# A decoder kernel's late attention: the value sums of a quarter moved ahead of its third product for the maxima and its second pair of scores

**Profile.** How to read it: one execution, slowest core, us unless ns; L and a number is a source line. 1 busy time by engine, 2 the same in 40 slices (tenths; PEclk the granted TensorE clock), 3 DMA queues, 4 the chain that set the end, 5 groups by cost and what they waited for, 6 DMA issues and landing times.

```text
span 933.5 us, 17734 instructions
## 1 busy us (share of the span) xinstructions
PE 795.5 (85%) x7042; PEld 405.9 (43%) x7045; DVE 668.4 (72%) x1513; ACT 547.7 (59%) x797; POOL 339.3 (36%) x422
## 2 busy tenths in 40 slices
PE   2799999998998888899999688878888869999555
PEld 0355555555555545556565323323333323343224
DVE  4877777776555647888888858888888824545697
ACT  3265655565666655544555166767768667668454
POOL 2434344432244554200000024445554640531654
PEclk9999999999999989999999759999999997999857
DMA  9100000001000000000000000000000000000001
GB/s 258 69 2 1 1 1 2 1 1 52 1 2 1 2 1 2 1 1 1 1 1 1 1 1 2 1 1 2 2 2 2 2 1 1 0 1 0 0 1 46
DMA packets 3905, 10.97 MB, mean 12 GB/s; under 512 B 1110, under 2 KB 1622, under 8 KB 3491
## 3 DMA queue, kind: packets, MB, share of 16 engines
q1 hardware_dynamic: 3824, 9.83, 3.3%
HBM read 8.78 MB, written 1.05 MB: 11 GB/s over the span
## 4 chain that ended last, share of the span: by engine, by line
PE 57%; DVE 22%; ACT 10%; issue 5%; POOL 4%; DMA 1%; SPq 0%; POOLq 0%; DVEq 0%; ACTq 0%
PE sum_bank L1672 14%; PE pair_bank L1446 9%; DVE Mneg L1151 9%; PE ring_bank L1446 8%; PE ring_bank L1591 8%; PE sum_bank L1446 5%; PE pair_bank L1623 3%; ACT probs L774 3%; POOL ex L569 2%; DVE stats L1005 2%; PE ring_bank L1681 2%; ACT O L725 2%; PE ring_bank L1606 1%; POOL probs L638 1%; PE pair_bank L1850 1%
## 5 line engine op out<-in xcount | busy, mean ns | idle before, releaser
L1151 DVE TENSOR_REDUCE Mneg<-ring_bank 128x1 f16<-128x512 f32 (+3 forms) x576 | 304.9, 573 | 69.5 <-PE ring_bank L1591 35.8
L774 ACT ACTIVATE probs<-pair_bank 128x1024 f32<-128x1024 f32 (+2 forms) x256 | 240.8, 970 | 84.9 <-PE pair_bank L1627 33.3
L630 POOL TENSOR_TENSOR diag<-probs,seen 128x256 f32<-128x256 f32 x128 | 93.5, 731 | 113.1 <-ACT probs L774 112.7
L584 POOL TENSOR_TENSOR probs<-Kf,c 128x2048 f16<-128x2048 f16 (+1 forms) x32 | 68.9, 2153 | 168.3 <-DVE Kf L1141 108.8
L1591 PE MATMUL ring_bank<-probs,Qr 128*128 128x77 f16 (+4 forms) x512 | 95.6, 253 | 15.0 <-DVE Mneg L1151 9.2
L1591 PE MATMUL ring_bank<-Kf,Qr 32*128 32x512 f16 x256 | 80.2, 407 | 32.4 <-DVE Mneg L1151 22.7
L1672 PE MATMUL sum_bank<-probs,Vone 128*9 128x128 f32 (+4 forms) x1024 | 92.7, 446 | 2.9 <-ACT probs L774 2.2
L538 POOL TENSOR_TENSOR rstd<-rstd,half 128x4 f32<-128x4 f32 x24 | 24.4, 1017 | 183.1 <-DVE rstd L1025 182.8
L832 ACT ACTIVATE probs<-pair_bank 128x512 f32<-128x512 f32 x72 | 42.6, 594 | 59.1 <-PE pair_bank L1446 59.1
L1623 PE MATMUL pair_bank<-Qf,probs 128*128 128x512 f16 (+4 forms) x320 | 74.0, 319 | 0.5 <-ACT probs L774 0.5
L1591 PEld LDWEIGHTS ring_bank<-probs,Qr 128*128 128x128 f16 x512 | 45.5, 98 | 56.2 <-issue 21.1
(11 more groups left out here) (274 smaller groups left out, 1653.8 us busy)
## 6 DMA issues: line engine op xcount, KB each, us to landing
stage<-w_split_dram SPq DMA_DIRECT2D x1, 2304.0 KB, 16.2
w<-w_down_dram SPq DMA_DIRECT2D x1, 1152.0 KB, 5.2
x<-x_in_dram SPq DMA_DIRECT2D x4, 256.0 KB, 4.1
out_dram<-x SPq DMA_DIRECT2D x4, 256.0 KB, 2.1
c<-k_dram SPq DMA_DIRECT2D x1, 641.0 KB, 5.6
diag<-pen_in_dram SPq DMA_DIRECT2D x1, 616.0 KB
w<-penT_in_dram SPq DMA_DIRECT2D x1, 616.0 KB
we<-w_slots_dram SPq DMA_DIRECT2D x1, 576.0 KB, 18.1
```

The source lines that it names most:

```text
L584: nc.gpsimd.tensor_tensor(alone[:, n % NG, :, 0:kw], Kf[:, n % NG, 0:kw].unsqueeze(1).to_broadcast([P, GH, kw]), c16[:, K_HEAD:K_HEAD + GH ...
L630: nc.gpsimd.tensor_tensor(diag[:, u], probs[:, u].rearrange("p (r c) -> p r c", r=2)[:, :, k * P:(k + 1) * P], seen[:].unsqueeze(1).to_bro ...
L774: nc.scalar.activation(probs[:parts, (i * units + u) % slots].rearrange("p (a b) -> p a b", a=2)[:, :, 0:width], pair[:, :, 0:width], ACT. ...
L1151: last_part = nc.vector.tensor_reduce(Mneg[:, i % 2, t:t + tiles, 32 * g + M_ROW], bank[:, c:c + tiles * w].rearrange("p (t k) -> p t k", ...
```

**Timings so far.**

| what | value |
|---|---|
| time, median of 3 runs | 937.64 us (934.11 to 937.92) |
| profiled execution: its time, its span | 935.62 us, 933.5 us |
| busy share of the span: PE, DVE, ACT, POOL | 85%, 72%, 59%, 36% |
| busy in the stretch from 570 to 755 us, all of it late attention: PE, DVE, ACT, POOL | 157.58, 149.26, 133.02, 97.31 of 185.00 us |
| granted TensorE clock in that stretch | 1.00 |

**Task.**

```python
def _L1_attn_ref(content, Wq, Wk, Wv):          # content: one batch, layer-normed
    Q = (content @ Wq).reshape(b, n, HEADS, HEAD_DIM)
    K = (content @ Wk).reshape(b, n, HEADS, HEAD_DIM)
    V = (content @ Wv).reshape(b, n, HEADS, HEAD_DIM)
    scores = jnp.einsum('bqhd,bkhd->bhqk', Q, K) / math.sqrt(HEAD_DIM)
    alpha = jax.nn.softmax(scores, axis=-1)
    causal = jnp.tril(jnp.ones((n, n), dtype=bool))
    alpha = jnp.where(causal, alpha, jnp.zeros((), dtype=alpha.dtype))
    Y = jnp.einsum('bhqk,bkhd->bqhd', alpha, V).reshape(b, n, d)
    return Y
```

**Modification.** For late groups, the stage of value sums of a quarter is issued behind the second product for the maxima and ahead of the third, instead of behind the second pair of scores, the selection of keys and the turn of the maxima. The third product and the second pair of scores follow it. The order within a quarter, with M for a product for the maxima, is before: M, scores A, M, M, scores B, selection or turn, sums of the quarter before, M. It is after: M, scores A, M, sums of the quarter before, M, scores B, selection or turn, M. The new parameter `half` of `sum_values` is not given by any call, so each stage is still issued whole.

```diff
-            def sum_values(n, s):
+            def sum_values(n, s, half=None):
...
-                parts = sum_parts(ph, s)
-                if s == 0:
+                parts = list(enumerate(sum_parts(ph, s)))
+                if half is not None:
+
+                    parts = parts[1:] if half else parts[:1]
+                if s == 0 and not half:
...
-                if ph == "late":
+                if ph == "late" and half != 0:
                     pe.wait_ge(sm["diag_ready"], (n - LATE) * units + 2 * s + 2)
...
-                mm.then_inc(sm["pv_done"], 1)
+                if half != 0:
+                    mm.then_inc(sm["pv_done"], 1)
...
                     scores(n, j, last=1)
                     if m < end:
                         maxima(m, mj, first=1, last=2)
+                    of = n if j else n - 1
+                    done = [] if first and j == 0 else stages_of(group_of(of)[0], (j - 1) % 4)
+                    split = side_by_side and group_of(of)[0] == "late"
+                    if split:
+                        for s in done:
+                            sum_values(of, s)
                     if side_by_side and m < end:
                         maxima(m, mj, first=2, last=3)
                     scores(n, j, first=1)
...
                     if m < end and not side_by_side:
                         maxima(m, mj, first=2, last=3)
 
-                    of = n if j else n - 1
-                    done = [] if first and j == 0 else stages_of(group_of(of)[0], (j - 1) % 4)
-                    for s in done:
-                        sum_values(of, s)
+                    if not split:
+                        for s in done:
+                            sum_values(of, s)
                     if m < end:
                         maxima(m, mj, first=3)
```

More of the change, by code:

```diff
@@ L1660, in sum_values @@
                 pe.wait_ge(sm["s_free"], CREDIT + units_before(n) + 2 * s + 2)
-                if ph == "late":
+                if ph == "late" and half != 0:
                     pe.wait_ge(sm["diag_ready"], (n - LATE) * units + 2 * s + 2)
                 m = C if ph == "cross" else P
-                for e, (weights, k, q0, q1, c) in enumerate(parts):
+                for e, (weights, k, q0, q1, c) in parts:
                     for g in range(GH):
```

**Forecast.** The prediction took a closed loop of 3.84 us to set the pace of late quarters of about 3.46: 0.38 times 63 is 24 us more, so 962 us, from 945 to 978.

**Outcome.** Slower: a run takes 3.4% more time than it did.

The changed kernel takes 969.85 us (median of 4 runs, 966.11 to 972.40) against 936.67 us for the kernel before; the ratio is 1.0344, with a 95% interval from 1.0318 to 1.0369. It is slower by 33 us. The profiled execution took 972.31 us, its span is 970.1 us.

A forecast was written before the change was run, and what follows sets the result against it.

The forecast's parts named there:

- The main cause: Late attention: sums ahead of the second score pair close a loop through exponential and diagonal product; slower, chance 0.86.
- The rival of VectorE's supply: Late stage, posed with the follow-up runs: third product behind the sums starves VectorE; swapped back, 935 to 948 us; no chance given.
- The step that TensorE's waits for VectorE should shrink: Late attention: VectorE empties its banks while TensorE waits for GpSimd; gains nothing while the loop sets the pace.
- The 41 us that the prediction began with: Late attention before the change: TensorE's loss to ring banks that VectorE still holds, read as 41 us.
- the growth of a quarter: Late attention: quarters of about 3.46 us rise to 3.84, 0.38 times 63, 24 us.
- a loop of 3.84 us: Late attention: 0.69 to the exponential, 0.97, 0.08 + 0.73 to the diagonal product's end, sums 1.27, release 0.1.
- first hop, from pair to exponential: Start of the loop in a late quarter: from the start of a pair to its exponential, 0.69 us.
- That the longest of them would not rise: Late attention: quarters already longer than the loop don't rise; no size given.
- what was let cancel: Late attention: long quarters that don't rise against heavy ones that may grow by their own spill; taken to cancel.

**Why the prediction was right, and where a term was off.**

**The main cause stands as forecast.** Ahead of the second pair of scores, the value sums close a loop from one quarter to the next: second pair, its exponential on ScalarE, its diagonal product on GpSimd, the sums, the next second pair. The changed kernel takes 969.85 us against 936.67, and the trace shows the loop's turn as 3.64 us, where a light quarter took 3.25 on average before (a group of four took 13.02 us, and 15.05 after). Counted from second pair to second pair, two of a light group's four turns stand at the loop's 3.64 us (3.18 and 2.70 before), which is 22 us in 16 groups. Three kinds of runs bear the loop out. With the sums left in their new place and only their last products waiting for the diagonal product, the kernel took 944.43 us, so 25 of the 33 us came back, and those two turns were 3.29 and 2.74. With one more product of GpSimd in every turn, which takes 0.69 us of it, the turn rose from 3.64 to 4.32 us and the time to 1036.26. The same added product in the kernel before, where the sums stand behind the second pair, cost 5 us (941.99), since there it falls in a quarter of slack.

**The rival of VectorE's supply fell.** It might have been that the third product for the maxima, held behind the sums, left VectorE without work. With that product put ahead of the sums and the loop left closed, the kernel took 994.02 us, not less; and the 944.43 us above were reached with that product still behind the sums. The step that TensorE's waits for VectorE should shrink did not hold: in the stretch from 570 to 755 us they are 22.4 us in 55 quarters before and 18.7 us in 47 after, about 0.4 us a quarter in both. The waits ahead of the products for the maxima did get fewer, but new ones stand ahead of the selections. The 41 us that the prediction began with adds waits of the weight loads to those of the products that follow them, which are largely the same waits: TensorE's products stood still for only 27.4 us of those 185 us in all.

**The step that was mis-sized is the growth of a quarter.** The prediction set a loop of 3.84 us against a mean quarter of 3.46 and got 0.38 us for 63 quarters, 24 us, so 962 us; measured were 33 us, within the range of 945 to 978. Both terms were too high. The loop is 3.64: its first hop, from pair to exponential, had been read as 0.69 us from a quarter's first pair, at a place where ScalarE was still writing queries (its operation L750 began at 644.62 and lasts 0.69 us), and where ScalarE stands ready it is 0.47. And 3.46 was a mean over light and heavy quarters. A loop sets a floor under each quarter, so it has to be held against the light ones: from second pair to second pair a light group's four were 3.23, 3.18, 2.70 and 3.90, and after the change they are 3.81, 3.64, 3.64 and 3.95, a growth of 0.51 each on average, 32 us over 64. That the longest of them would not rise is as the prediction had it.

**Of what was let cancel, some of each side was seen.** Some heavy quarters gave time back, where the prediction had them only stand or grow: from stage to stage, one with projections fell from 4.56 to 3.77 us. The reading that its work now fills time in which TensorE waits was not tried. Others grew, from 4.46 to 5.29 and from 4.89 to 5.52 us. The other side was paid in part by the clock. The profiled execution has a granted clock of 1.00 from 570 to 755 us before and of 0.97 after, and six intervals of the late stage, of 4.3 to 5.4 us at a granted clock of 0.50 to 0.71, stand where others in the same place took 3.6 to 4.0, some 7 us together. At the start of the stage half of that came back, since the first three intervals, at a granted clock of 0.50 to 0.70 before, took 17.45 us before and 14.06 after. Two more intervals, of 4.83 and 4.64 us where 3.81 is usual, are at a granted clock of 1.00 and 0.99. In the first of them GpSimd is still at the statistics of a normalisation until 641.36 us, its diagonal products come behind that, and the sums wait for them:

```profile
641.54 2.20 POOL L630 TENSOR_TENSOR diag<-probs,seen 128x256 f32<-128x256 f32 x3
...
643.10 0.41 PE L1675 MATMUL sum_bank<-probs,only_sum 128*9 128x128 f32 x8 [1.12 <-POOL diag L630]
```

So other work on GpSimd is in the loop too. No such cost was in the prediction, nor one of the clock.

**What the two parts of the change cost.** With the old order in the first quarter of each group the kernel took 962.97 us, with the new order in that quarter alone 941.76. So the three consecutive quarters carry 26 of the 33 us, and one quarter alone about 5: a loop that is closed in one quarter and open in the next only moves one stage forward (the interval behind it rose to 3.85 us, the one ahead of it fell to 2.69).

**What stays open.** With the diagonal products read last, 7 us of the 33 remain. In a light group they lie in the turn from the first quarter's second pair to the next one's: 3.81 us in this kernel and in the changed one, 3.23 in the kernel before, which is 9 us in 16 groups. The loop through GpSimd doesn't hold this turn, since it is as long with the loop opened. ScalarE's copy of the sum bank is not its cause either: moved earlier as well, it left the turn at 3.79 us and the time at 942.76. TensorE waits there for a ring bank that ScalarE still reads its keys from, 0.56 us in the changed kernel and 0.71 with the copy moved, and no such wait of its products is seen in the kernel before from 570 to 755 us; that this is the cause was not tried. With the third product ahead of the sums the kernel lost 24 us on top of the changed kernel: 12 in one interval of each group, most of the rest at a lower clock. Why that interval grew and the clock fell was not tried.

**What to carry to other kernels.**

In a program that several engines run in order, moving a step ahead of another one can close a loop across engines without adding any work: before moving it, follow what it waits for back to the last instruction of its own kind, and add up the hops and lengths of one turn. Hold that sum against each period, the lightest above all, and not against their mean, and read each hop where the engine that takes over is idle. And ask whether the step needs all that it waits for at its start: here a wait moved from the head of the stage to its last products gave back three quarters of the loss without moving the stage.

**What the runs showed of the hardware.**

TensorE's granted clock fell in kernels in which it waited more, with no single wait of its products longer than 1.1 us (the changed kernel) and 2.2 us (the one with the longer loop) in the stretch shown. The windows of the kernel before, the changed kernel and the changed kernel with one more product of GpSimd, each from 570 to 755 us (busy time and instructions of PE, PEld, DVE, ACT and POOL, then the granted clock, the DMA share and GB/s):

```profile
570.00:755.00 185.00, 157.58 (x1834) 60.47 (x1834) 149.26 (x271) 133.02 (x163) 97.31 (x169) 1.00 0.01 1
```

```profile
570.00:755.00 185.00, 143.11 (x1586) 53.32 (x1583) 134.78 (x238) 117.56 (x141) 82.56 (x141) 0.97 0.01 1
```

```profile
570.00:755.00 185.00, 140.44 (x1269) 48.23 (x1265) 108.12 (x192) 93.13 (x112) 90.75 (x151) 0.80 0.00 1
```

The mean is made of two levels. In the changed kernel it is 1.00 from 655.0 to 663.9 us and 0.50 in this window:

```profile
667.70:670.00 2.30, 2.24 (x24) 0.82 (x24) 0.54 (x1) 0.03 (x1) 0.72 (x1) 0.50 0.00 0
```

That is 1.2 instead of 2.4 GHz; there a stage of sums takes 2.26 us (667.76 to 670.02) where 1.20 is usual, and in the 3.1 us from 660.7 to 663.8, shortly before the clock fell, TensorE had been busy for 1.87. The Trainium skill, "TensorE: Matmul & The Clock Gate", section "What's actually happening", says that "the default state is throttled, and activity releases the throttle". These three windows agree in direction: the less of the stretch TensorE was busy, the lower the granted clock. The rule isn't strict: with the third product ahead of the sums TensorE was busy for 145.95 us of the same stretch, more than in the changed kernel, and the granted clock is 0.91. A product takes longer at the lower clock, so busy time is raised by what it would explain. What is seen is that waits on TensorE's path can come with more than their own length: of the about 65 us that the longer loop cost in the changed kernel, 36 are its length at the full clock, and the intervals of 5.59 instead of 4.32 us are at a granted clock of 0.50 to 0.76.
